# Reordering the first loads of an eight-core recurrent layer: constants on a second queue, six x tiles in buffers of their own

### What does this kernel compute?

```python
xn = layernorm(x)
k, v, r = xn @ Wk.T, xn @ Wv.T, sigmoid(xn @ Wr.T)
kv = k * v
# over the 4096 positions of a sequence:
wkv[t] = state + exp(time_first) * kv[t]
state = exp(-exp(time_decay)) * state + kv[t]
s = (r * wkv) @ Wo.T
Wmix = einsum('k,kod->od', weights, W[ids]); bmix = weights @ b[ids]
g = silu(xn @ Wmix.T + bmix)
out = x + s * g
```

### Which lines change?

The constants and the identity are loaded by ScalarE's queue, at its start. The first six x tiles get buffers of their own (`head_rows`, in the space of `outr`, which is not written until the own chunks), so tiles 0 to 3 are asked for without a wait; tiles 4 to 8 are asked for when weight blocks 2 to 6 have landed. Weight block 0 moves behind the scale and shift of tile 1, block 1 behind that of tile 2, and all the others, with the first two mixing blocks, behind that of tile 3. In the first chunk, the tiles of the next chunk are transposed behind slots 4, 5, 6 and 7 and no longer behind 0, 2, 4 and 6, and their statistics, scale and normalization move with them; from the second chunk on the slots are the same.

```diff
+def tr_slot(t):
+    c, tb = divmod(t, TPC)
+    return 4 + tb if c == 1 else NB * (c - 1) + 2 * tb
+
+def tile_at(slot):
+    c = slot // NB + 1
+    for tb in range(TPC):
+        t = TPC * c + tb
+        if tr_slot(t) == slot and t < TPC * N_CHUNK:
+            return t
+    return None
...
+    head_rows = [outr[t // 2][:].bitcast(F32)[:, (t % 2) * D:(t % 2 + 1) * D]
+                 for t in range(N_HEAD)]
...
+    def rows_of(t):
+        return head_rows[t] if t < N_HEAD else xbuf[t % 3][:]
...
         # TensorE, slot n
-                    if eb % 2 == 0 and c + 1 < N_CHUNK:
-                        transposes(TPC * (c + 1) + eb // 2)
+                    t = tile_at(n)
+                    if t is not None:
+                        transposes(t)
...
         # VectorE
-            stats(TPC)
...
-                    t = TPC * (c + 1) + eb // 2 + 1
-                    if eb % 2 == 0 and t < TPC * N_CHUNK:
+                    t = tile_at(n + 2)
+                    if t is not None:
                         stats(t)
...
         # ScalarE
+            e.dma_start(out=s_cst[:], in_=d_cst).then_inc(q_cst, 16)
+            e.dma_start(out=s_ident[:], in_=d_identb).then_inc(q_ident, 16)
...
-            normalize(TPC)
...
-                    if eb % 2 == 0 and c + 1 < N_CHUNK:
+                    t = tile_at(n)
+                    if t is not None:
                         keep_transposed(t)
-                    if eb % 2 == 1 and t + 1 < TPC * N_CHUNK:
-                        normalize(t + 1)
+                    t = tile_at(n + 1)
+                    if t is not None:
+                        normalize(t)
...
         # SyncE
-                if t >= 3:
+                if t >= N_HEAD + 3:
                     e.wait_ge(a_norm, t - 2)
-                    e.wait_ge(q_x[t % 3], 16 * (t // 3))
+                    e.wait_ge(q_x[t % 3], 16 * (t // 3 - N_HEAD // 3))
+                elif t >= TPC:
+                    e.wait_ge(q_wkv[t - 2], 16)
...
-            load_x(0)
-            e.dma_start(out=s_cst[:], in_=d_cst).then_inc(q_cst, 16)
-            e.dma_start(out=s_ident[:], in_=d_identb).then_inc(q_ident, 16)
-            for t in range(1, TPC * N_CHUNK):
+            for t in range(TPC * N_CHUNK):
                 load_x(t)
...
         # GpSimd
-            e.dma_start(out=w_kv[:, 0:2 * D], in_=d_wkv[0]).then_inc(q_wkv[0], 16)
...
-            for t in range(TPC):
-                scale_and_shift(t)
-                e.dma_start(out=w_kv[:, (t + 1) * 2 * D:(t + 2) * 2 * D],
-                            in_=d_wkv[t + 1]).then_inc(q_wkv[t + 1], 16)
-            scale_and_shift(TPC)
-            for eb in range(5, NB):
-                e.dma_start(out=w_kv[:, eb * 2 * D:(eb + 1) * 2 * D],
-                            in_=d_wkv[eb]).then_inc(q_wkv[eb], 16)
+            scale_and_shift(0)
+            scale_and_shift(1)
+            load_w(0)
+            scale_and_shift(2)
+            load_w(1)
+            scale_and_shift(3)
+            for eb in range(2, NB):
+                load_w(eb)
+            load_mix(0)
+            load_mix(1)
...
-                    t = TPC * (c + 1) + eb // 2 + 1
-                    if eb % 2 == 0 and t < TPC * N_CHUNK:
+                    t = tile_at(n + 2)
+                    if t is not None:
                         scale_and_shift(t)
-                    if c == 0 and eb in (1, 3):
-                        load_mix(eb // 2)
```

More of the change, by code:

```diff
@@ L31 @@
 N_MIX = 16
+N_HEAD = 6
 MIX_FIRST = 12
@@ L105, in build_program @@
     q_ident = sem("q_ident")
+    q_xh = [sem(f"q_xh{i}") for i in range(N_HEAD)]
     q_x = [sem(f"q_x{i}") for i in range(3)]
@@ L146, in build_program, with wait_rows @@
     g_nmr = sem("g_nmr")
+    def rows_of(t):
+        return head_rows[t] if t < N_HEAD else xbuf[t % 3][:]
+    def wait_rows(e, t):
+        if t < N_HEAD:
+            e.wait_ge(q_xh[t], 16)
+        else:
+            e.wait_ge(q_x[t % 3], 16 * (t // 3 - N_HEAD // 3 + 1))
     with nc.Block() as block:
@@ L229, in stats @@
             def stats(t):
-                e.wait_ge(q_x[t % 3], 16 * (t // 3 + 1))
+                wait_rows(e, t)
                 if t >= 2:
@@ L234, in stats @@
                     e.bn_stats(s_st[t % 2][:, 6 * h:6 * (h + 1)],
-                               xbuf[t % 3][:, h * CH:(h + 1) * CH]).then_inc(v_stat, 1)
+                               rows_of(t)[:, h * CH:(h + 1) * CH]).then_inc(v_stat, 1)
                 e.wait_ge(v_stat, 2 * t + 2)
@@ L323, in normalize @@
                     e.wait_ge(t_tr, t - 1)
-                e.activation(xn[t % 2][:], xbuf[t % 3][:], AF.Identity,
+                e.activation(xn[t % 2][:], rows_of(t), AF.Identity,
                              bias=s_nmr[t % 2][:], scale=s_rstd[t % 2][:]).then_inc(a_norm, 1)
@@ L361, in _ @@
                                      AF.Sigmoid).then_inc(a_r, 1)
-                    t = TPC * (c + 1) + eb // 2
-                    if eb % 2 == 0 and c + 1 < N_CHUNK:
+                    t = tile_at(n)
+                    if t is not None:
                         keep_transposed(t)
-                    if eb % 2 == 1 and t + 1 < TPC * N_CHUNK:
-                        normalize(t + 1)
+                    t = tile_at(n + 1)
+                    if t is not None:
+                        normalize(t)
                     u = mix_at(n)
@@ L383, in load_x @@
             def load_x(t):
-                if t >= 3:
+                if t >= N_HEAD + 3:
                     e.wait_ge(a_norm, t - 2)
-                    e.wait_ge(q_x[t % 3], 16 * (t // 3))
+                    e.wait_ge(q_x[t % 3], 16 * (t // 3 - N_HEAD // 3))
+                elif t >= TPC:
+                    e.wait_ge(q_wkv[t - 2], 16)
+                done = q_xh[t] if t < N_HEAD else q_x[t % 3]
                 src = d_xw if t < TPC * N_WARM else d_x
                 row = (t % (TPC * N_WARM)) * P
-                e.dma_start(out=xbuf[t % 3][:],
-                            in_=src[row:row + P, :]).then_inc(q_x[t % 3], 16)
+                e.dma_start(out=rows_of(t), in_=src[row:row + P, :]).then_inc(done, 16)
             def load_xt(n):
@@ L437, in load_mix, with load_w @@
                 e.dma_start(out=wst[u % 2][:], in_=d_wsel[u]).then_inc(q_mix[u % 2], 16)
-            e.dma_start(out=w_kv[:, 0:2 * D], in_=d_wkv[0]).then_inc(q_wkv[0], 16)
+            def load_w(eb):
+                e.dma_start(out=w_kv[:, eb * 2 * D:(eb + 1) * 2 * D],
+                            in_=d_wkv[eb]).then_inc(q_wkv[eb], 16)
             e.memset(s_half[:], -0.5).then_inc(g_half, 1)
             e.wait_ge(g_half, 1)
-            for t in range(TPC):
-                scale_and_shift(t)
-                e.dma_start(out=w_kv[:, (t + 1) * 2 * D:(t + 2) * 2 * D],
-                            in_=d_wkv[t + 1]).then_inc(q_wkv[t + 1], 16)
-            scale_and_shift(TPC)
-            for eb in range(5, NB):
-                e.dma_start(out=w_kv[:, eb * 2 * D:(eb + 1) * 2 * D],
-                            in_=d_wkv[eb]).then_inc(q_wkv[eb], 16)
+            scale_and_shift(0)
[8 more added lines that the diff above has]
+            load_mix(1)
             for c in range(N_CHUNK):
                 for eb in range(NB):
-                    t = TPC * (c + 1) + eb // 2 + 1
-                    if eb % 2 == 0 and t < TPC * N_CHUNK:
+                    n = NB * c + eb
+                    t = tile_at(n + 2)
+                    if t is not None:
                         scale_and_shift(t)
-                    if c == 0 and eb in (1, 3):
-                        load_mix(eb // 2)
                     if c == 1 and eb in (1, 3):
@@ L464, in _ @@
                                     in_=d_wo[h]).then_inc(q_wo[h], 16)
-                    u = mix_at(NB * c + eb)
+                    u = mix_at(n)
                     if u is not None and u + 2 < N_MIX:
```

### Where does the old version spend its time?

One profiled execution on the slowest core, in us unless ns is written; L12 is line 12 of the kernel. 1 busy time (PEld: TensorE's weight loads), 2 busy tenths in 40 slices (PEclk: granted clock), 3 DMA queues, 4 the chain that ended last, 5 costly groups with the idle time before them and its releaser, 6 DMA issues.

```text
span 459.9 us, 7142 instructions; the slowest of 8 cores (457.0 to 459.9 us)
## 1 busy us (share of the span) xinstructions
PE 418.6 (91%) x2176; PEld 191.7 (42%) x2176; DVE 275.9 (60%) x493; ACT 160.9 (35%) x214; POOL 64.8 (14%) x129
## 2 busy tenths in 40 slices
PE   0269988998989999999999999999999999999995
PEld 0234444343434444444444444444444444444442
DVE  1417767667667667777777777766774344344343
ACT  2444343454353345444434444422223112212211
POOL 2421312311312321111111122100000000000000
PEclk9999999999999999999999999999999999999999
DMA  7999964998695939547557449930004777876752
GB/s 162 196 198 173 200 152 85 184 182 172 98 182 99 186 100 156 144 57 129 138 63 146 113 68 160 151 128 0 0 2 85 165 143 149 158 152 150 163 97 68
DMA packets 18181, 59.27 MB, mean 129 GB/s; under 512 B 2272, under 2 KB 2272, under 8 KB 15584
## 3 DMA queue, kind: packets, MB, share of 16 engines
q0 software_dynamic: 4032, 25.17, 37.6%
q1 hardware_dynamic: 14112, 33.66, 29.1%
HBM read 75.59 MB, written 8.39 MB: 183 GB/s over the span
## 4 chain that ended last, share of the span: by engine, by line
PE 64%; DVE 11%; issue 9%; POOL 6%; DMA 5%; ACT 3%; DVEq 1%; POOLq 0%; SPq 0%; ACTq 0%
PE pv L162 24%; PE pk L162 13%; PE pr L162 12%; PE pk L217 12%; DVE s_st L234 5%; DMA xbuf<-xw 5%; DVE y_sb L281 4%; POOL s_nmr L429 3%; ACT k_sb L353 2%; POOL s_rstd L426 2%; PE pt L156 1%; PE pm L173 1%; DVE s_mv L239 1%; POOL s_vep L423 1%; ACT xn L324 1%
## 5 line engine op out<-in xcount | busy, mean ns | idle before, releaser
L162 PE MATMUL pk<-xnt,w_kv 128*128 128x512 bf16 x512 | 122.8, 383 | 1.4 <-ACT xnt L330 1.4
L162 PE MATMUL pv<-xnt,w_kv 128*128 128x512 bf16 x512 | 121.5, 380 | 0.0
L275 DVE TENSOR_TENSOR kv_sb<-k_sb,pv 128x512 f32<-128x512 f32 x64 | 44.0, 688 | 68.7 <-ACT k_sb L353 33.6
L281 DVE TENSOR_TENSOR_SCAN y_sb<-s_dec,carry,kv_sb 128x512 f32<-128x512 f32 x64 | 82.3, 1285 | 2.6
L162 PEld LDWEIGHTS pv<-xnt,w_kv 128*128 128x128 bf16 x512 | 50.3, 98 | 61.1 <-issue 1.1
L162 PEld LDWEIGHTS pk<-xnt,w_kv 128*128 128x128 bf16 x512 | 48.2, 98 | 61.0 <-issue 10.1
L324 ACT ACTIVATE xn<-xbuf,s_nmr,s_rstd 128x1024 bf16<-128x1024 f32 x32 | 39.7, 1240 | 76.7 <-POOL s_nmr L429 75.6
L162 PE MATMUL pr<-xnt,w_r 128*128 128x512 bf16 x256 | 60.5, 379 | 0.0
L162 PE MATMUL pv<-outr,w_o 128*128 128x512 bf16 x256 | 60.5, 379 | 0.0
L217 PE MATMUL pk<-xnt,w_m 128*128 128x512 bf16 x256 | 60.5, 379 | 0.0
L234 DVE BATCH_NORM_STATS2 s_st<-xbuf 128x6 f32<-128x512 f32 x64 | 41.1, 684 | 20.8 <-DMA xbuf<-xw 20.5
(11 more groups left out here) (36 smaller groups left out, 221.4 us busy)
## 6 DMA issues: line engine op xcount, KB each, us to landing
wst<-wsel POOLq DMA_DIRECT2D x16, 1024.0 KB, 11.9
xbuf<-xw SPq DMA_DIRECT2D x16, 512.0 KB, 11.1
xbuf<-x SPq DMA_DIRECT2D x16, 512.0 KB, 10.3
xbuf<-xt SPq DMA_DIRECT2D x32, 256.0 KB, 4.9
w_kv<-wkv POOLq DMA_DIRECT2D x8, 512.0 KB, 10.7
yt<-kv_sb SPq DMA_DIRECT2D x16, 256.0 KB, 3.6
yt<-y_sb SPq DMA_DIRECT2D x16, 256.0 KB, 3.7
w_r<-wr POOLq DMA_DIRECT2D x2, 1024.0 KB, 11.4
```

Source lines behind the costliest of these rows:

```text
L162: mm = e.matmul(bank[:], weights[:, base + db * P: base + (db + 1) * P], moving[:, db * CH:(db + 1) * CH], start=(db == 0), stop=(db == NB ...
L275: e.tensor_tensor(out=kv_sb[n % 2][:], in0=k_sb[n % 2][:], in1=pv[n % 2][:], op=ALU.mult).then_inc(v_kv, 1)
L281: e.tensor_tensor_scan(out=y_sb[n % 2][:, 1:1 + CH], data0=s_dec[:, eb:eb + 1].broadcast_to((P, CH)), data1=kv_sb[n % 2][:], initial=carry ...
```

### How fast was the old version?

| what | value |
|---|---|
| measured times | 461.5, 460.91, 530.51 us |
| profiled execution | 461.6 us, span 459.9 us |
| TensorE (PE) busy | 418.6 us, 91% of the span |
| VectorE (DVE) busy | 275.9 us, 60% |
| ScalarE (ACT) busy | 160.9 us, 35% |
| GpSimd (POOL) busy | 64.8 us, 14% |
| granted TensorE clock | 0.998 to 1.0 on all cores |

### What was predicted before the run?

TensorE was taken to wait for data before and inside the first chunk. A start about 7 us earlier and a chunk of 34 instead of 35.7 us gain 8 to 9 us, less 0.5 for transfers: 453.0 us, range 450.3 to 457.5.

### Did it help?

The edit hardly moved the run time (+0.27%).

The changed kernel takes 462.56 us against 461.41 us before (medians of 15 runs each), a ratio of 1.0027 with a 95% interval of 1.0017 to 1.0036. It is about 1 us slower, where 453.0 us was forecast. One of the runs before took 530.51 us, a slower state that some executions of any of these kernels fall into; the ratios leave such runs out. The profiled execution after has a span of 461.7 us on its slowest core (457.3 to 461.7 us over the eight).

A forecast was written before the change was run, and what follows sets the result against it.

The forecast's parts named there:

- The start, forecast 7 us earlier: Before the first chunk: with tiles 0 to 3 asked for first, first product near 19.5 us instead of 26.64.
- the arrival of the first tiles: At the head: tile 1, which reached VectorE at 12.39 us, should be ready at about 7 us.
- the first normalization: At the head, on ScalarE: stays near 8.5 us and opens a serial chain of four normalizations of 1.24 us.
- The time from tile 1 to the first product: Before the first chunk: ScalarE's four normalizations and four copies, transposes between, lead from about 7 to near 19.5 us.
- The first chunk, forecast 34 us long: First projections, 35.7 us before: slow first pair 6.4, seven pairs at 2 x 1.72, four transposes at 0.45, copy wait 1.3.
- The second chunk, forecast to run as before: After the first chunk: what follows runs in the old order, so most of the 8 to 9 us gain lasts.
- Transfers, forecast at 0.5 us: DMA queues: eight weight blocks and eight tiles end near 47 us, later blocks queue closer to use; 0.5 us taken off.
- The way to the other side that was named: Weight blocks miss slots, tile 8 behind block 6 stalls VectorE, mixing blocks late: 463 us; slower by over 2% given 0.03.

### Why was the prediction wrong?

**Main cause.** The change made two things meet, and it takes both to make tiles late: x tiles 7 and 8 are asked for only when weight blocks 5 and 6 have landed (39.5 and 43.6 us), and the first two mixing blocks stand in GpSimd's queue right behind the last weight block. From 48 us the x tiles take turns with mixing packets of twice the size and move at half the rate (15 packets per us, beside weight blocks 31). On the slowest core VectorE then waited 3.9 and 4.8 us for the two tiles, TensorE idled for 3.9 us and lost about another 3.2 us to the lower clock (two products took until 6.65 us after their start, where 3.45 us is the warm time). On average over the cores the first two chunks took 6.3 us longer than with the mixing blocks issued later (39.6 and 36.6 us against 36.1 and 33.8 us). That is more than the gain of the start, 5.6 us on average. Issuing the two mixing blocks later, with everything else as changed, gave 456.4 us instead of 462.6; taking away the waits on weight blocks gave 457.4 us; both together 457.8 us. Moving the mixing blocks early in the old kernel, which asked for its tiles some 20 us ahead, gave 461.5 us against 461.4.

**The start, forecast 7 us earlier.** The direction was right, the size was not: 5.6 us were gained on average over the cores (27.2 to 21.6 us), 4.2 us between the slowest ones (26.64 to 22.44 us). The term that was mis-sized is the arrival of the first tiles. Tile 1 was put at about 7 us, and was read at 9.1 us on average (12.5 before) and at 9.93 us on the slowest core. Tile 0 came later than before, at 6.6 instead of 5.0 us on average, so the first normalization did not stay near 8.5 us as forecast; it started at 10.54 us on the slowest core. The time from tile 1 to the first product came out right: 7 to 19.5 us was forecast, 12.5 us, and 12.5 to 12.6 us were measured on all eight cores. Putting the constants first was no remedy and no great harm: with them back behind tile 0, tile 0 came at 5.5 instead of 7.35 us on the same core, but tile 1 at 9.4 us on average and the first product at 21.9 instead of 21.6 us.

**The first chunk, forecast 34 us long.** On the slowest core it took 63.01 - 22.44 = 40.6 us with the late tiles, and on the same core 58.34 - 21.99 = 36.4 us once the mixing blocks were issued later. Most of the 2.4 us above 34 are waits of TensorE for a normalization at the packed transposes, which the forecast left out (1.24 us at the first, 0.2 us at each of the next three). On average over the cores the chunk went from 34.8 to 36.1 us with the mixing blocks issued later; it became longer and not shorter. The second chunk, forecast to run as before, went from 35.0 to 33.8 us and gave that back. So the move of the transposes gains nothing in all: with the transposes at the old slots and no waits on weight blocks the kernel took 457.2 us, with them at slots 4 to 7 457.4 us.

**Transfers, forecast at 0.5 us.** This step failed outright. It added up the queues' work (weight blocks 3.8 us, tiles 1.65 us each, an end near 47 us) as if whoever needs a transfer first got it first. The total was about right: with the mixing blocks issued later the weight blocks ran out between 44 and 48 us on the slowest core of the changed kernel. But two loaded queues shared by turns, and a tile of 1.65 us of work took 4 us beside weight blocks and 8.5 us beside mixing blocks. The term put at 0.5 us measured 6.2 us: the changed kernel took 462.6 us, and 456.4 us with the mixing blocks issued later. The way to the other side that was named (tile 8 held behind block 6, 463 us) is near to what happened, but only in part: weight blocks did not miss their slots, a late request alone was harmless, and the mixing blocks' part in it was not seen. That 463 us came so close to 462.6 us is in part luck. The stated range ended at 457.5 us and left this outcome out.

**What stays of the gain.** Wherever tiles 7 and 8 were not late, the time fell by what was gained ahead of the first product (start of the first product as the mean of the eight cores of one profiled execution, time as the median of all runs):

| kernel | first product, us | earlier by | time, us | faster by |
|---|---|---|---|---|
| before | 27.2 | | 461.4 | |
| mixing blocks issued later | 22.2 | 5.0 | 456.4 | 5.0 |
| no waits on weight blocks, transposes at the old slots | 23.0 | 4.2 | 457.2 | 4.2 |
| no waits on weight blocks | 23.3 | 3.8 | 457.4 | 4.0 |
| no waits, and mixing blocks issued later | 23.6 | 3.6 | 457.8 | 3.6 |
| as changed (late tiles) | 21.6 | 5.6 | 462.6 | -1.2 |

So what is gained ahead of the first product does last to the end. Why tile 1 is not there before 9 us, with nothing but tiles and constants in the queues, stays open.

### What carries over to other kernels?

- Before a load is moved behind another, list for each transfer when it is asked for, when it is needed, and what is on the other queues in between; the queues' total work says nothing about who comes first. Here a tile asked for 12 us ahead of its use came 3.9 us late beside a backlog of blocks with packets twice its own.
- A prefetch for a later stage (here the mixing blocks) is best issued when the loads with a near deadline are in; where the tiles were asked for some 20 us ahead the order did not matter, where it was 12 to 16 us it cost 6 us.
- A stall of TensorE can cost more than its length: look at the granted clock and count the slow products behind it.

### What did the runs show of the hardware that was not expected?

- Two queues that are both loaded alternate one packet for one packet, with 8 KB packets against 4 KB ones as with equal ones: 61 beside 60 and 126 beside 126 packets in 4 us. The queue with the small packets got the smaller share of the bytes (0.24 beside 0.49 MB), and its rate halved when the other's packets doubled.
- After an idle stretch of 3.9 us in mid-kernel TensorE had the lower clock for the next transposes (1.01 us instead of 0.61) and nearly two products (3.57 and 3.20 us instead of 1.89). Not every stall of some 3 us did this: on core 4 of the same execution TensorE idled for 3.1 us, up to 43.4 us, and the granted clock stayed at 1.00, while on core 3 an idle stretch of 2.7 us was followed by products of 3.57 and 2.31 us.
- Two small transfers of 0.1 MB in 288 packets of under 512 bytes, asked for beside tile 0 on another queue, go with a later tile 0: it was read at 5.0 to 7.4 us over the cores, and at 4.4 to 5.6 us with the two behind it on the tiles' queue.
